# Output normalisations, one GpSimd step and the last down products put in another order (attention + ternary FFN, one core)

## The chip, the cores and the metric

The kernel runs on one core of a Trainium2 chip. A core has five engines with an instruction stream each: TensorE (PE, matrix products), VectorE (DVE), ScalarE (ACT), GpSimd (POOL) and SyncE (SP, which here issues DMAs). An engine works through its stream in order; between engines there are only semaphores. The metric is device time in microseconds, the median of repeated executions.

## The reference

Two batches of 1024 tokens, 256 wide. Attention with a compressive memory, a residual and a layer norm; then a gated FFN (1024 hidden) with ternary weights, a residual and a layer norm. All of it is float32.

```python
x = _layernorm(x + attention(x, Wq, Wk, Wv, memory, memory_norm, memory_weight))
wu, wg, wd = ternary_quant(W_up), ternary_quant(W_gate), ternary_quant(W_down)
up = einsum('bsd,ed->bse', x, wu)
gate = einsum('bsd,ed->bse', x, wg)
hidden = silu(up) * gate
x = _layernorm(x + einsum('bse,de->bsd', hidden, wd))
```

## The kernel before, in words

The first 700 us are projections and attention: 32 steps over (quarter of the queries, head group, batch, half), in which VectorE takes row maxima, ScalarE exponentials and TensorE both products. The change does not touch these.

The FFN works on four chunks g = 0 to 3 of 512 tokens (`CHUNKS`; a chunk is four tiles of 128 tokens). The hidden width is cut into eight pieces of 128, r = 0 to 7 (`ER`). Activations are held as two 16-bit parts, high and low, so each product is run twice. For a piece:

- TensorE makes up and gate (`up_gate`, 8 matmuls of 512 columns, L1282) into banks 0 to 3, two pieces alternating. Piece n may start only when VectorE has made the hidden product of piece n - 2 (`hid_done`).
- ScalarE applies the activation (L683), later it rounds the product of the piece before to 16 bits (`high_hidden`, L626).
- VectorE multiplies activation and gate (`make_hidden`, L916; "product" below). It waits for the activation, for the gate, and for GpSimd to have finished with the product three pieces earlier.
- GpSimd makes the low part (`low_hidden`, L478; "low part" below).

When all eight low parts of a chunk are there, the down products (`down`, L1297, 64 matmuls of 256 columns) fill two banks, each for two token tiles. TensorE's written order is: pieces 0 to 3 of chunk g, the down products of chunk g - 1, the turn of chunk g + 1 (`turn_rows`, L1265), pieces 4 to 7 of chunk g. ScalarE copies the turned chunk out as its high half (`high_pieces`, L618) behind the activation of piece 3, VectorE its low half (`low_pieces`, L901). After the last chunk come its down products alone (`down_last`, L1181), piece after piece over all four tiles.

VectorE adds each pair of tiles of the down products to the residual (`add_down`, L925), takes row sums (`bn_stats`, L866), mean and variance (`bn_aggr`, L869), adds epsilon (L871); GpSimd raises to the power -0.5 (`rsqrt`, L472: "root"); VectorE applies mean and root (`norm_apply`, L877) into one of two output buffers, and SP stores it. The layer norm between attention and FFN goes the same way (`add_attention`, L887, `attention_stats`, `attention_apply`). That of chunk 3 is the last and falls into chunk 1 of the FFN.

The order on every engine is written out by hand, in loops (VectorE's from L1012), where one buffer each of `stat`, `mv` and `rstd` serves all chunks.

Of the kernel before, what the change touches and what calls it, by code (L numbers as in the profile page):

```python
# [31 lines left out]
P = 128  # L32
BATCH, SEQ, DM = 2, 1024, 256
# [9 lines left out]
CHUNKS = BATCH * SEQ // HALF  # L43
TPC = HALF // P
# [19 lines left out]
ER = DE // P  # L64
# [11 lines left out]
def attention_ffn_kernel(nc, x, Wq, Wk, Wv, memory, memory_norm, memory_weight, W_up, W_gate, W_down, out):  # L76
    with ExitStack() as ctx:  # L77
        def sb(name, shape, dt=F32):
            return ctx.enter_context(nc.sbuf_tensor(name, shape, dt))

        def sem(name):
            return ctx.enter_context(nc.semaphore(name))


        xr = sb("xr", [P, BATCH * SEQ // P, DM])
# [43 lines left out]
        downT = kop[:, 0, 0:4, :].rearrange("p h s -> p (h s)").bitcast(BF16).rearrange("p (r d) -> p r d", r=ER)  # L129
# [9 lines left out]
        stat = sb("stat", [P, TPC, 6])  # L139
# [5 lines left out]
        ps = ctx.enter_context(nc.psum_tensor("ps", [P, 8, HALF], F32))  # L145
# [88 lines left out]
        y_done, stat_done, var_done, rstd_done = sem("y_done"), sem("stat_done"), sem("var_done"), sem("rstd_done")  # L234
# [3 lines left out]
        hhi_done, hlo_done = sem("hhi_done"), sem("hlo_done")  # L238
        down_ready, y2_done, yout_done = sem("down_ready"), sem("y2_done"), sem("yout_done")
# [22 lines left out]
        def chunk(g):  # L262

            b, hs = g % 2, g // 2
            return b, hs, slice(TB * b + TPC * hs, TB * b + TPC * (hs + 1))

        def out_parts(g):

            return [slice(0, TPC)] if g + 1 < CHUNKS else [slice(0, 2), slice(2, TPC)]
# [5 lines left out]
        def hidden_piece(g, e, r):  # L275

            if g == 0:
                return (hp_hi, hp_lo)[e][:, r, :]
            return hp[:, g % 2, e, r, :]
# [115 lines left out]
        def _(pool):  # L395
# [74 lines left out]
            def rsqrt(n, sts=slice(0, TPC)):  # L470
                pool.wait_ge(var_done, n + 1)
                pool.tensor_tensor(rstd[:, sts], rstd[:, sts], negexp[:, sts], ALU.pow).then_inc(rstd_done, 1)  # L472

            def low_hidden(g, rs):
                for rr in rs:
                    n = ER * g + rr
                    pool.wait_ge(hhi_done, n + 1)
                    pool.tensor_tensor(hidden_piece(g, 1, rr), hid[n % 3][:, :], hidden_piece(g, 0, rr), ALU.subtract).then_inc(hlo_done, 1)  # L478
# [20 lines left out]

            low_hidden(0, [6, 7])  # L500
            for g in range(1, CHUNKS):
                low_hidden(g, range(0, 2))
                if g == 1:
                    rsqrt(3)
                low_hidden(g, range(2, 5))
                rsqrt(3 + g)
                low_hidden(g, range(5, ER))
            for h, sts in enumerate(out_parts(CHUNKS - 1)):
                rsqrt(2 * CHUNKS - 1 + h, sts)

# [181 lines left out]
        def _(dve):  # L692
            v = nc.vector
# [165 lines left out]
                        dst = downT[:, 4 * (k - 4):4 * (k - 3), :].rearrange("p r d -> p (r d)")  # L859
                    v.tensor_copy(dst, ps[:, k if k < 4 else k - 2, :].bitcast(BF16)).then_inc(tt_copied, 1)  # L860

            def norm_stats(n, y, sts):

                before = 8 * n if n < 8 else 8 * n - 4
                for st in sts:
                    v.bn_stats(stat[:, st, :], y[:, st, :]).then_inc(stat_done, 1)  # L866
                dve.wait_ge(stat_done, before + len(sts))
                for st in sts:
                    v.bn_aggr(mv[:, st, :], stat[:, st, :]).then_inc(stat_done, 1)  # L869
                dve.wait_ge(stat_done, before + 2 * len(sts))  # L870
                v.tensor_scalar(rstd[:, sts.start:sts.stop], mv[:, sts.start:sts.stop, 1], LN_EPS, None, ALU.add).then_inc(var_done, 1)  # L871

            def norm_apply(n, y, dst, done, sts):

                dve.wait_ge(rstd_done, n + 1)  # L875
                for st in sts:
                    v.tensor_scalar(dst[:, st, :], y[:, st, :], mv[:, st, 0:1], rstd[:, st:st + 1],  # L877
                                    ALU.subtract, ALU.mult).then_inc(done, 1)

            def add_attention(g):  # L880

                b, hs, tiles = chunk(g)
                y = xr[:, tiles, :]
                dve.wait_ge(sel_used, (14, 16, 30, QUADS)[g])
                for st in range(TPC):
                    yt = y[:, st, :].rearrange("p (n k) -> p n k", n=NQ)
                    v.scalar_tensor_tensor(out=yt, in0=attn[:, NQ * hs:NQ * (hs + 1), b, st, :], scalar=w1[:, 3:4], in1=yt,  # L887
                                           op0=ALU.mult, op1=ALU.add).then_inc(y_done, 1)

            def attention_stats(g):  # L890
                dve.wait_ge(y_done, TPC * (g + 1))
                norm_stats(g, xr[:, chunk(g)[2], :], range(TPC))

            def attention_apply(g):
                y = xr[:, chunk(g)[2], :]
                norm_apply(g, y, y, z_done, range(TPC))

            def low_pieces(g):
                for kc in range(KC):
                    dve.wait_ge(zhi_done, KC * g + kc + 1)  # L900
                    v.scalar_tensor_tensor(out=zp[:, g % 2, 1, kc, :], in0=ps[:, zbank(g, kc), :], scalar=ZTOP,  # L901
                                           in1=zp[:, g % 2, 0, kc, :], op0=ALU.mult, op1=ALU.subtract).then_inc(zlo_done, 1)

            def make_hidden(n):

                dve.wait_ge(silu_done, n + 1)
                dve.wait_ge(gate_ready, n + 1)
                if n >= 3:
                    dve.wait_ge(hlo_done, n - 2)
                scalar = hscale[:, 2:3]  # L910
                if n < ER:
                    scalar = 0.5 * HID / ZTOP ** 2
                    v.scalar_tensor_tensor(out=silu[n % 2][:, :], in0=silu[n % 2][:, :], scalar=1.0, in1=ps[:, n % 2, :],
                                           op0=ALU.add, op1=ALU.mult).then_inc(swish_done, 1)
                    dve.wait_ge(swish_done, n + 1)
                v.scalar_tensor_tensor(out=hid[n % 3][:, :], in0=ps[:, 2 + n % 2, :], scalar=scalar,  # L916
                                       in1=silu[n % 2][:, :], op0=ALU.mult, op1=ALU.mult).then_inc(hid_done, 1)
# [11 lines left out]
            def out_stats(g, sts):  # L929
                dve.wait_ge(y2_done, 2 * g + sts.stop // 2)  # L930
                norm_stats(CHUNKS + g + (sts.start > 0), xr[:, chunk(g)[2], :], range(sts.start, sts.stop))

            def out_apply(g, sts):
                b, _, tiles = chunk(g)
                if g >= 2:
                    dve.wait_ge(out_done[b], 16)
                norm_apply(CHUNKS + g + (sts.start > 0), xr[:, tiles, :], yout[:, b, :, :], yout_done, range(sts.start, sts.stop))
# [70 lines left out]
            full = slice(0, TPC)  # L1008
# [1 line left out]
            make_hidden(7)  # L1010
            normalize(ITERS - 1, 3)
            for g in range(1, CHUNKS):  # L1012
                make_hidden(ER * g)
                if g == 1:
                    add_attention(3)
                make_hidden(ER * g + 1)
                if g == 1:
                    attention_stats(3)
                for r in (2, 3):
                    make_hidden(ER * g + r)  # L1020
                for h in range(2):
                    add_down(g - 1, h)
                if g == 1:
                    attention_apply(3)
                if g + 1 < CHUNKS:
                    low_pieces(g + 1)
                for r in (4, 5):
                    make_hidden(ER * g + r)
                out_stats(g - 1, full)
                for r in (6, 7):  # L1030
                    make_hidden(ER * g + r)
                out_apply(g - 1, full)
            for h, sts in enumerate(out_parts(CHUNKS - 1)):
                add_down(CHUNKS - 1, h)
                out_stats(CHUNKS - 1, sts)
# [4 lines left out]
        def _(pe):  # L1040
            pe.wait_ge(ident_ready, 2)
            pe.wait_ge(w_in, 48)
            for kc in range(KC):
                for f in range(3):
                    last = pe.transpose(ps[:, kc, P * f:P * (f + 1)], wraw[:, f, P * kc:P * (kc + 1)], identf[:, :])
# [127 lines left out]
            def down_last(g):  # L1173

                pe.wait_ge(y2_done, 2 * g)
                pe.wait_ge(zlo_done, KC * CHUNKS)
                for r in range(ER):
                    pe.wait_ge(hlo_done, ER * g + r + 1)
                    for st in range(TPC):
                        for e in range(2):  # L1180
                            last = pe.matmul(ps[:, 4 + st, 0:DM], hidden_piece(g, e, r)[:, P * st:P * (st + 1)], downT[:, r, :],  # L1181
                                             start=(r == 0 and e == 0), stop=(r == ER - 1 and e == 1))
                        if r == ER - 1 and st % 2:
                            last.then_inc(down_ready, 1)

            def select(i, c):

# [216 lines left out]
```

## Time and profile before

| | us |
|---|---|
| median of 3 runs | 799.44 (798.46 to 800.22) |
| the profiled execution | 799.39 |
| its span | 797.5 |
| TensorE / VectorE / ScalarE / GpSimd busy | 751.7 / 717.5 / 646.8 / 151.2 |

The span runs from the first to the last event of the profile; 1.9 us of the execution lie around it. In a timeline each row has the start, the busy time, the engine, line and operation, output from inputs, and how many instructions are merged. In brackets stands how long the engine had been idle, and who ended that. A row's busy time of a matmul group ends after the last result; the next group starts before that, because matmuls are pipelined.

### The profile page before, as it was taken

To read this page: it belongs to the slowest core of one execution; us is meant where nothing else is said; L and a number is where in the kernel's file an instruction comes from. 1 tells how busy PE (TensorE), PEld (TensorE's weight loads), DVE (VectorE), ACT (ScalarE), POOL (GpSimd) and SP (SyncE) were. 2 spreads that over 40 slices of the span, in tenths; PEclk is the share of its full clock that TensorE was granted. 3 is DMA by queue.
4 is the path that set the end of the run, shared out by engine and by line. 5 is a ranking of instruction groups with operands and counts; after the bars stand their busy time and mean duration, and the time that the engine had idled before them with its cause. 6 is when DMAs were issued, how large, how long until landed. Compare 5 with 4: busy or idle time off the path is not lost. (4 is left out here: it accounts for less than half of the span.)

```text
span 797.5 us, 18204 instructions
## 1 busy us (share of the span) xinstructions
PE 751.7 (94%) x7116; PEld 249.3 (31%) x7116; DVE 717.5 (90%) x878; ACT 646.8 (81%) x1189; POOL 151.2 (19%) x222
## 2 busy tenths in 40 slices
PE   7786899999999999999999999999999999999996
PEld 4533322222222222222222222222222223335554
DVE  4957899999999999999999999999999998677556
ACT  4334599999999999999999999999999998874442
POOL 5413152636100000000000000000000001234444
PEclk9779599999999999999999999999999999999998
DMA  5875302020000001000000000000000000000001
GB/s 154 273 199 126 88 23 76 22 76 23 23 23 23 22 23 38 26 23 22 23 23 22 23 23 23 23 23 23 23 23 22 23 3 2 2 1 1 28 28 53
DMA packets 22165, 33.84 MB, mean 42 GB/s; under 512 B 5760, under 2 KB 17920, under 8 KB 21504
## 3 DMA queue, kind: packets, MB, share of 16 engines
q1 hardware_dynamic: 21104, 27.44, 12.9%
q10 hardware_dynamic: 976, 5.24, 1.8%
q8 instruction: 56, 0.92, 0.5%
q14 instruction: 29, 0.24, 0.1%
HBM read 21.92 MB, written 9.96 MB: 40 GB/s over the span
## 5 line engine op out<-in xcount | busy, mean ns | idle before, releaser
L783 DVE TENSOR_REDUCE mx<-ps 128x1 f32<-128x1024 f32 x512 | 586.9, 1216 | 14.3 <-PE ps L1120 13.9
L654 ACT ACTIVATE prob<-ps 128x512 f32<-128x512 f32 x1024 | 556.4, 597 | 48.6 <-PE ps L1154 35.8
L1168 PE MATMUL ps<-prob,vop 128*32 128x256 f32 x4096 | 327.6, 392 | 9.9 <-ACT acc_sb L643 9.9
L1154 PE MATMUL ps<-qop,kop 51*128 51x512 bf16 x1024 | 310.3, 385 | 1.6 <-DVE attn L810 0.8
L1120 PE MATMUL ps<-kop,qop 48*128 48x512 f16 x1024 | 304.5, 390 | 4.9 <-DMA qop<-q_pieces 2.2
L1168 PEld LDWEIGHTS ps<-prob,vop 128*32 128x32 f32 x4096 | 81.1, 108 | 216.7 <-issue 108.4
L1154 PEld LDWEIGHTS ps<-qop,kop 51*128 51x128 f16 x1024 | 60.5, 94 | 213.9 <-ACT prob L654 180.9
L436 POOL TENSOR_TENSOR mpc<-mx,zeros 128x16 bf16<-128x16 f32 x32 | 7.2, 224 | 498.3 <-DVE mx L783 498.3
L1282 PE MATMUL ps<-qop,upT 128*128 128x512 f16 x256 | 59.5, 380 | 5.5 <-DVE rest L916 5.4
L1120 PEld LDWEIGHTS ps<-kop,qop 48*128 48x128 bf16 x1024 | 53.2, 94 | 15.6 <-issue 9.9
L478 POOL TENSOR_TENSOR prob<-rest,prob 128x512 f16<-128x512 f32 x24 | 28.1, 1181 | 35.4 <-ACT prob L626 35.4
L1282 PEld LDWEIGHTS ps<-qop,upT 128*128 128x128 bf16 x256 | 23.4, 97 | 36.0 <-DVE rest L916 7.2
L683 ACT ACTIVATE elu_e<-ps,hscale 128x512 f32<-128x512 f32 x24 | 16.4, 687 | 17.7 <-PE ps L1282 17.7
L1095 PE MATMUL ps<-prob,WT 128*128 128x512 f32 (+1 forms) x48 | 26.6, 692 | 3.9 <-ACT prob L525 2.0
L916 DVE SCALAR_TENSOR_TENSOR rest<-ps,hscale,elu_e 128x512 f32<-128x512 f32 x24 | 17.7, 747 | 11.0 <-ACT elu_e L683 5.9
L925 DVE SCALAR_TENSOR_TENSOR xr<-ps,hscale,xr 128x512 f32<-128x512 f32 x8 | 6.0, 750 | 18.1 <-PE ps L1297 15.8
L643 ACT ACTIVATE acc_sb<-ps 128x512 f32<-128x512 f32 x32 | 19.3, 605 | 2.3 <-PE ps L1168 2.3
L626 ACT ACTIVATE prob<-rest 128x512 f16<-128x512 f32 x24 | 15.0, 624 | 6.0 <-DVE rest L916 6.0
L1191 PE MATMUL ps<-identf,acc_sb 112*128 112x112 f32 x128 | 19.2, 272 | 0.0
L1060 PE MATMUL ps<-memd,sig 128*128 128x130 f32 x64 | 15.0, 379 | 3.6 <-issue 2.3
L525 ACT ACTIVATE prob<-ps 128x512 f32<-128x512 f32 x8 | 4.7, 600 | 14.9 <-PE ps L1072 14.9
L427 POOL TENSOR_TENSOR xr<-xr,amem 128x256 f32<-128x256 f32 x16 | 11.5, 726 | 27.8 <-DVE amem L753 27.8
(117 smaller groups left out, 426.2 us busy)
## 6 DMA issues: line engine op xcount, KB each, us to landing
qop<-q_pieces SPq DMA_DIRECT2D x64, 192.0 KB, 3.2
q_pieces<-pcs SPq DMA_DIRECT2D x16, 192.0 KB, 4.7
q_pieces<-upT SPq DMA_DIRECT2D x16, 192.0 KB, 3.4
xr<-in_L_attn_x SPq DMA_DIRECT2D x4, 512.0 KB, 5.7
k_pieces<-pck SPq DMA_DIRECT2D x12, 128.0 KB, 2.4
kop<-k_pieces SPq DMA_DIRECT2D x4, 384.0 KB, 4.9
out<-kop SPq DMA_DIRECT2D x3, 512.0 KB, 2.9
fraw<-in_L_ffn_W_up ACTq DMA_DIRECT2D x1, 1024.0 KB, 7.2
```

What stands on the lines that cost most here:

```text
L478: pool.tensor_tensor(hidden_piece(g, 1, rr), hid[n % 3][:, :], hidden_piece(g, 0, rr), ALU.subtract).then_inc(hlo_done, 1)
L643: nc.scalar.activation(acc_sb[:, c % 2, :], ps[:, ACC, :], ACT.Copy).then_inc(acc_saved, 1)
L654: nc.scalar.activation(prob[:, t % PSLOTS, :], ps[:, 4 + slot_of(t) % 3, :], ACT.Exp, scale=SCALE).then_inc(prob_done, 1)
L683: nc.scalar.activation(silu[r % 2][:, :], ps[:, r % 2, :], ACT.Silu, scale=hscale[:, 4:5]).then_inc(silu_done, 1)
L783: v.tensor_reduce(mx[:, c % 2, p:p + 1], ps[:, 2 * (p % 2):2 * (p % 2) + 2, :], AX.XY, ALU.max, negate=True).then_inc(max_done, 1)
L916: v.scalar_tensor_tensor(out=hid[n % 3][:, :], in0=ps[:, 2 + n % 2, :], scalar=scalar, in1=silu[n % 2][:, :], op0=ALU.mult, op1=ALU.mult). ...
L1095: last = pe.matmul(ps[0:np_, proj_bank(ch, j), :], WT[:, kc, P * j:P * j + np_], xT[:, kc, ch % 2, :], start=(kc == 0), stop=(kc == KC - 1))
L1120: last = pe.matmul(ps[:, 2 * (p % 2) + half, :], qop[rows, c, j, P * st:P * (st + 1)], kop[rows, b, HG * hg + j, :], start=True, stop=True)
L1154: pe.matmul(ps[:, 4 + slot_of(t) % 3, :], kop[rows, b, HG * hg + j, key:key + P], qop[rows, c, j, :], start=True, stop=True).then_inc(scor ...
L1168: last = pe.matmul(ps[VW * j:VW * (j + 1), ACC, cols], vop[:, b, key_tile(t), HG * hg + j, :], prob[:, t % PSLOTS, cols], start=(group == ...
L1191: last = pe.transpose(ps[:, MISC, SEL0 + SELW * st:SEL0 + SELW * (st + 1)], acc_sb[0:SELW, c % 2, P * st:P * (st + 1)], identf[0:SELW, 0:S ...
L1282: last = pe.matmul(ps[:, 2 * w + r % 2, :], upT[:, w, kc, P * r:P * (r + 1)], zp[:, g % 2, e, kc, :], start=(kc == 0 and e == 0), stop=(kc ...
```

## The change

It has four parts.

1. VectorE, chunks 1 to 3: the row sums of the chunk before are taken in two halves, one after piece 4 and one after piece 5; mean, variance and epsilon follow after piece 6. The application (`out_apply`) no longer follows piece 7: it stands behind piece 3 of the next chunk, ahead of `add_down`; for chunk 2 it still stands behind chunk 3's piece 7.
2. VectorE, chunk 1: `add_attention(3)`, its statistics and its application stood behind products 0, 1 and behind the two `add_down`; now they stand together behind product 3, ahead of `add_down`.
3. GpSimd: the root of that layer norm stands behind low part 2 (it was behind 1); the roots of the outputs stand behind low part 5 (behind 4).
4. TensorE: `down_last` takes pieces 0 to 3 for all four tiles, then pieces 4 to 7 for tiles 0 and 1, then for tiles 2 and 3; the first pair is announced after 48 of the 64 matmuls.

```diff
--- before.py
+++ after.py
@@ -499,12 +499,12 @@
 
             low_hidden(0, [6, 7])
             for g in range(1, CHUNKS):
-                low_hidden(g, range(0, 2))
+                low_hidden(g, range(0, 3))
                 if g == 1:
                     rsqrt(3)
-                low_hidden(g, range(2, 5))
+                low_hidden(g, range(3, 6))
                 rsqrt(3 + g)
-                low_hidden(g, range(5, ER))
+                low_hidden(g, range(6, ER))
             for h, sts in enumerate(out_parts(CHUNKS - 1)):
                 rsqrt(2 * CHUNKS - 1 + h, sts)
 
@@ -859,16 +859,24 @@
                         dst = downT[:, 4 * (k - 4):4 * (k - 3), :].rearrange("p r d -> p (r d)")
                     v.tensor_copy(dst, ps[:, k if k < 4 else k - 2, :].bitcast(BF16)).then_inc(tt_copied, 1)
 
-            def norm_stats(n, y, sts):
-
-                before = 8 * n if n < 8 else 8 * n - 4
+            def sum_rows(y, sts):
+
                 for st in sts:
                     v.bn_stats(stat[:, st, :], y[:, st, :]).then_inc(stat_done, 1)
+
+            def close_stats(n, sts):
+
+                before = 8 * n if n < 8 else 8 * n - 4
                 dve.wait_ge(stat_done, before + len(sts))
                 for st in sts:
                     v.bn_aggr(mv[:, st, :], stat[:, st, :]).then_inc(stat_done, 1)
                 dve.wait_ge(stat_done, before + 2 * len(sts))
                 v.tensor_scalar(rstd[:, sts.start:sts.stop], mv[:, sts.start:sts.stop, 1], LN_EPS, None, ALU.add).then_inc(var_done, 1)
+
+            def norm_stats(n, y, sts):
+
+                sum_rows(y, sts)
+                close_stats(n, sts)
 
             def norm_apply(n, y, dst, done, sts):
 
@@ -929,6 +937,11 @@
             def out_stats(g, sts):
                 dve.wait_ge(y2_done, 2 * g + sts.stop // 2)
                 norm_stats(CHUNKS + g + (sts.start > 0), xr[:, chunk(g)[2], :], range(sts.start, sts.stop))
+
+            def out_sums(g, h):
+
+                dve.wait_ge(y2_done, 2 * g + 2)
+                sum_rows(xr[:, chunk(g)[2], :], range(2 * h, 2 * h + 2))
 
             def out_apply(g, sts):
                 b, _, tiles = chunk(g)
@@ -1010,26 +1023,26 @@
             make_hidden(7)
             normalize(ITERS - 1, 3)
             for g in range(1, CHUNKS):
-                make_hidden(ER * g)
+                for r in range(4):
+                    make_hidden(ER * g + r)
                 if g == 1:
                     add_attention(3)
-                make_hidden(ER * g + 1)
-                if g == 1:
                     attention_stats(3)
-                for r in (2, 3):
-                    make_hidden(ER * g + r)
+                    attention_apply(3)
+                else:
+                    out_apply(g - 2, full)
                 for h in range(2):
                     add_down(g - 1, h)
-                if g == 1:
-                    attention_apply(3)
                 if g + 1 < CHUNKS:
                     low_pieces(g + 1)
-                for r in (4, 5):
-                    make_hidden(ER * g + r)
-                out_stats(g - 1, full)
-                for r in (6, 7):
-                    make_hidden(ER * g + r)
-                out_apply(g - 1, full)
+                make_hidden(ER * g + 4)
+                out_sums(g - 1, 0)
+                make_hidden(ER * g + 5)
+                out_sums(g - 1, 1)
+                make_hidden(ER * g + 6)
+                close_stats(CHUNKS + g - 1, range(TPC))
+                make_hidden(ER * g + 7)
+            out_apply(CHUNKS - 2, full)
             for h, sts in enumerate(out_parts(CHUNKS - 1)):
                 add_down(CHUNKS - 1, h)
                 out_stats(CHUNKS - 1, sts)
@@ -1174,14 +1187,15 @@
 
                 pe.wait_ge(y2_done, 2 * g)
                 pe.wait_ge(zlo_done, KC * CHUNKS)
-                for r in range(ER):
-                    pe.wait_ge(hlo_done, ER * g + r + 1)
-                    for st in range(TPC):
-                        for e in range(2):
-                            last = pe.matmul(ps[:, 4 + st, 0:DM], hidden_piece(g, e, r)[:, P * st:P * (st + 1)], downT[:, r, :],
-                                             start=(r == 0 and e == 0), stop=(r == ER - 1 and e == 1))
-                        if r == ER - 1 and st % 2:
-                            last.then_inc(down_ready, 1)
+                for rs, sts in ((range(0, 4), range(TPC)), (range(4, ER), range(0, 2)), (range(4, ER), range(2, TPC))):
+                    for r in rs:
+                        pe.wait_ge(hlo_done, ER * g + r + 1)
+                        for st in sts:
+                            for e in range(2):
+                                last = pe.matmul(ps[:, 4 + st, 0:DM], hidden_piece(g, e, r)[:, P * st:P * (st + 1)], downT[:, r, :],
+                                                 start=(r == 0 and e == 0), stop=(r == ER - 1 and e == 1))
+                    if rs.stop == ER:
+                        last.then_inc(down_ready, 1)
 
             def select(i, c):
```

VectorE in chunk 1, before: from product 0 (`rest<-`) on, with `add_attention` (`xr<-attn`), the statistics and the application (`xr<-xr,mv,rstd`).

```order
L916 SCALAR_TENSOR_TENSOR rest<-ps,hscale,elu_e 128x512
L887 SCALAR_TENSOR_TENSOR xr<-attn,w,xr 128x256 x4
L916 SCALAR_TENSOR_TENSOR rest<-ps,hscale,elu_e 128x512
L866 BN_STATS stat<-xr 128x6 x4
L869 BN_AGGR mv<-stat 128x2 x4
L871 TENSOR_SCALAR rstd<-mv 128x4
L916 SCALAR_TENSOR_TENSOR rest<-ps,hscale,elu_e 128x512 x2
L925 SCALAR_TENSOR_TENSOR xr<-ps,hscale,xr 128x512 x2
L877 TENSOR_SCALAR xr<-xr,mv,rstd 128x256 x4
L901 SCALAR_TENSOR_TENSOR qop<-ps,qop 128x512 x2
L916 SCALAR_TENSOR_TENSOR rest<-ps,hscale,elu_e 128x512 x2
```

The same place after the change.

```order
L924 SCALAR_TENSOR_TENSOR rest<-ps,hscale,elu_e 128x512 x4
L895 SCALAR_TENSOR_TENSOR xr<-attn,w,xr 128x256 x4
L865 BN_STATS stat<-xr 128x6 x4
L872 BN_AGGR mv<-stat 128x2 x4
L874 TENSOR_SCALAR rstd<-mv 128x4
L885 TENSOR_SCALAR xr<-xr,mv,rstd 128x256 x4
L933 SCALAR_TENSOR_TENSOR xr<-ps,hscale,xr 128x512 x2
L909 SCALAR_TENSOR_TENSOR qop<-ps,qop 128x512 x2
L924 SCALAR_TENSOR_TENSOR rest<-ps,hscale,elu_e 128x512
```

The four products stand together, and 13 instructions of the layer norm stand between product 3 and the two `add_down` (`xr<-ps,hscale,xr`).

VectorE from product 4 of a chunk to the next chunk's `add_down`, before; `kop<-` is the output buffer.

```order
L916 SCALAR_TENSOR_TENSOR rest<-ps,hscale,elu_e 128x512 x2
L866 BN_STATS stat<-xr 128x6 x4
L869 BN_AGGR mv<-stat 128x2 x4
L871 TENSOR_SCALAR rstd<-mv 128x4
L916 SCALAR_TENSOR_TENSOR rest<-ps,hscale,elu_e 128x512 x2
L877 TENSOR_SCALAR kop<-xr,mv,rstd 128x256 x4
L916 SCALAR_TENSOR_TENSOR rest<-ps,hscale,elu_e 128x512 x4
L925 SCALAR_TENSOR_TENSOR xr<-ps,hscale,xr 128x512 x2
```

The same place after the change.

```order
L924 SCALAR_TENSOR_TENSOR rest<-ps,hscale,elu_e 128x512
L865 BN_STATS stat<-xr 128x6 x2
L924 SCALAR_TENSOR_TENSOR rest<-ps,hscale,elu_e 128x512
L865 BN_STATS stat<-xr 128x6 x2
L924 SCALAR_TENSOR_TENSOR rest<-ps,hscale,elu_e 128x512
L872 BN_AGGR mv<-stat 128x2 x4
L874 TENSOR_SCALAR rstd<-mv 128x4
L924 SCALAR_TENSOR_TENSOR rest<-ps,hscale,elu_e 128x512 x5
L885 TENSOR_SCALAR kop<-xr,mv,rstd 128x256 x4
L933 SCALAR_TENSOR_TENSOR xr<-ps,hscale,xr 128x512 x2
```

The statistics are spread over products 4 to 7, and the application moved past the next chunk's products 0 to 3.

## Rows read from the trace of the kernel before

**Rows 1.** Page, busy time and share of the span of each engine.

```profile
PE 751.7 (94%) x7116; PEld 249.3 (31%) x7116; DVE 717.5 (90%) x878; ACT 646.8 (81%) x1189; POOL 151.2 (19%) x222
```

**Rows 2.** Windows, one stretch: its length, busy us by engine, PEclk, DMA share, GB/s.

```profile
729.00:745.00 16.00, 14.55 (x71) 6.59 (x70) 13.37 (x27) 10.29 (x17) 8.93 (x8) 1.00 0.10 34
```

**Rows 3.** Timeline of TensorE: start, busy us, line, output from inputs, count, idle before.

```profile
716.79 1.90 PE L1282 MATMUL ps<-qop,upT 128*128 128x512 f16 x8 [1.25 <-DVE rest L916]
...
719.93 1.90 PE L1282 MATMUL ps<-qop,upT 128*128 128x512 f16 x8 [1.24 <-DVE rest L916]
...
721.67 0.27 PE L1297 MATMUL ps<-kop,fraw 128*128 128x256 bf16 x1
...
729.53 7.07 PE L1282 MATMUL ps<-qop,upT 128*128 128x512 f16 x32
...
741.66 3.63 PE L1282 MATMUL ps<-qop,upT 128*128 128x512 f16 x16 [1.28 <-DVE rest L916]
...
745.12 7.15 PE L1297 MATMUL ps<-kop,prob 128*128 128x256 bf16 x64
...
752.98 7.07 PE L1282 MATMUL ps<-qop,upT 128*128 128x512 f16 x32
...
768.58 7.15 PE L1297 MATMUL ps<-kop,prob 128*128 128x256 bf16 x64
...
775.57 7.07 PE L1282 MATMUL ps<-qop,upT 128*128 128x512 f16 x32
...
782.47 7.15 PE L1181 MATMUL ps<-kop,prob 128*128 128x256 bf16 x64
```

**Rows 4.** Timeline of ScalarE, two rows of chunk 1.

```profile
713.97 1.28 ACT L683 ACT_TABLE_LOAD   x1
...
729.29 1.08 ACT L618 ACTIVATE qop<-ps 128x512 f16<-128x512 f32 x2 [6.13 <-PE ps L1265]
```

**Rows 5.** Timeline of VectorE, chunk 1, and one product of chunk 3 (last row).

```profile
716.65 2.56 DVE L887 SCALAR_TENSOR_TENSOR xr<-attn,w,xr 128x256 f32<-128x256 f32 x4
...
719.80 1.39 DVE L866 BATCH_NORM_STATS2 stat<-xr 128x6 f32<-128x256 f32 x4
...
721.64 0.17 DVE L871 TENSOR_SCALAR rstd<-mv 128x4 f32<-128x4 f32 x1
...
728.86 0.75 DVE L925 SCALAR_TENSOR_TENSOR xr<-ps,hscale,xr 128x512 f32<-128x512 f32 x1 [2.74 <-PE ps L1297]
...
729.52 1.37 DVE L877 TENSOR_SCALAR xr<-xr,mv,rstd 128x256 f32<-128x256 f32 x4
...
730.81 1.28 DVE L901 SCALAR_TENSOR_TENSOR qop<-ps,qop 128x512 f16<-128x512 f32 x2
...
732.01 0.74 DVE L916 SCALAR_TENSOR_TENSOR rest<-ps,hscale,elu_e 128x512 f32<-128x512 f32 x1
...
733.92 1.39 DVE L866 BATCH_NORM_STATS2 stat<-xr 128x6 f32<-128x256 f32 x4
...
737.36 3.58 DVE L877 TENSOR_SCALAR kop<-xr,mv,rstd 128x256 f32<-128x256 f32 x4
...
779.28 0.75 DVE L916 SCALAR_TENSOR_TENSOR rest<-ps,hscale,elu_e 128x512 f32<-128x512 f32 x1 [0.97 <-PE ps L1282]
```

**Rows 6.** Timeline of GpSimd, chunk 1.

```profile
717.47 1.46 POOL L478 TENSOR_TENSOR prob<-rest,prob 128x512 f16<-128x512 f32 x1 [2.29 <-ACT prob L626]
...
721.89 1.01 POOL L472 TENSOR_TENSOR rstd<-rstd,negexp 128x4 f32<-128x4 f32 x1
...
733.60 1.17 POOL L478 TENSOR_TENSOR prob<-rest,prob 128x512 f16<-128x512 f32 x1 [0.56 <-ACT prob L626]
```

**Rows 7.** Timeline of VectorE after the last down products.

```profile
789.23 0.75 DVE L925 SCALAR_TENSOR_TENSOR xr<-ps,hscale,xr 128x512 f32<-128x512 f32 x1 [2.26 <-PE ps L1181]
...
791.16 0.74 DVE L925 SCALAR_TENSOR_TENSOR xr<-ps,hscale,xr 128x512 f32<-128x512 f32 x1
...
794.16 0.74 DVE L877 TENSOR_SCALAR kop<-xr,mv,rstd 128x256 f32<-128x256 f32 x2 [0.34 <-POOL rstd L472]
```

## The prediction

> **What bounds the kernel now.** I read the page's busy shares first, then the windows of the last 100 us, then the timelines of TensorE and of the engine that each of its gaps names. TensorE is busy for 94% of the span [rows 1], so only its remaining gaps, and what follows its last matmul, can be shortened by moving work. The change touches the FFN, from about 714 us on. There the granted clock is 1.00, the 2.4 GHz level, also where TensorE waits now and then [rows 2]. Without a wait four pieces take 782.47 - 775.57 = 6.90 us, so one piece takes 1.725 us [rows 3]. Against this ruler the gaps are:
>
> - Piece 2 of chunk 1 starts at 716.79 and piece 3 at 719.93, 3.14 us later, which is 1.41 too many. The releaser is VectorE's product [rows 3]. VectorE had `add_attention(3)` of 2.56 us, 716.65 to 719.21, between the products 0 and 1 [rows 5].
> - Pieces 4 to 7 of chunk 1 with 0 to 3 of chunk 2 run from 729.53 to 745.12, 15.59 us instead of 2 x 6.90 = 13.80. That is 1.79 too many, mostly in the gap of 1.28 before 741.66 that VectorE's product ends [rows 3]. In front of these products stand the statistics from 733.92 and the application of 3.58 us from 737.36 [rows 5]. From chunk 2 to 3 it is 15.60 (752.98 to 768.58); behind chunk 3 there is no gap, because its down products come next.
> - The wait just before piece 2 of chunk 1 (1.25 us) has another cause: ScalarE loads an activation table at 713.97 for 1.28 us ahead of the first activation [rows 3, 4]. No edit touches it.
>
> After the last matmul the end is a chain: `add_down` of pair 0 at 789.23, its statistics, `add_down` of pair 1 only at 791.16, then statistics, root, and the last application at 794.16 [rows 7]. TensorE's 64 matmuls begin at 782.47 and are 7.15 us long [rows 3]. One takes 0.27 [rows 3], so they step by (7.15 - 0.27)/63 = 0.109, and the 64th ends at 789.62. Pair 1 is ready then, but VectorE is still with pair 0, whose last matmul was the 60th, ended at 789.17.
>
> **Part by part.** No instruction is added or removed on any engine; all costs are waits.
>
> Part 2, `add_attention(3)` out of the products. Product 1 now starts where `add_attention` did, 716.65, and ends near 717.4. Piece 3 then starts at 716.79 + 1.73 = 718.52 instead of 719.93. This gives 1.41, provided that the layer norm, now a chain between product 3 and product 4, isn't late. That chain, with durations as they stand beside GpSimd [rows 5, 6]: product 3 starts 0.08 us after its gate's end, as at 779.28 (the group from 775.57 steps by 1.725, and a piece's own last result is out 1.90 after its start) [rows 3, 5]. That is 718.52 + 1.90 + 0.08 = 720.50. `add_attention` comes 0.66 later, as one instruction of this length follows another from 728.86 to 729.52: 721.16. Then 2.56 for it, 0.03 to the next instruction, 2.01 for the statistics (719.80 to 721.81), 0.08 + 1.01 for the root, 0.10 back, 1.29 for the application (729.52 to 730.81), 0.66 for each of two `add_down`, 1.20 for `low_pieces` (to 732.01) and 0.75 for product 4: 10.35 in all, so 731.51. The down products start 1.74 after piece 3 and piece 4 another 7.86 later (721.67 to 729.53), at 728.12; piece 6, which needs product 4, at 728.12 + 3.45 = 731.57 [rows 3]. So the chain arrives with 0.06 us to spare, about what a semaphore takes. Behind the application, which waits for the root, both `add_down`, `low_pieces` and product 4 are queued on VectorE, and for product 4 TensorE waits: there any delay would be paid in full. The two things it could wait for besides are early: the second half of the down products (728.86 - 1.41 = 727.45) and ScalarE's copies of the next chunk (729.29 + 1.08 - 1.41 = 728.96) [rows 4, 5]. 2.56 is the harsher value, because GpSimd's 1.46 from 717.47 lay beside it [rows 6]; now low part 2 lies there for a shorter time. So the cost lies between 0 and some tenths, and I take 0.1. Part 3's root behind low part 2 costs nothing: low part 2 ends near 722 (product 2 at 719.5, ScalarE busy with the next activation first, then half of 1.08 and 1.17 [rows 4, 6]), long before the statistics are there at 725.8. Low part 3 can't block the root any more; it has to wait for ScalarE behind the chunk copies.
>
> Part 1, the boundaries. A product takes 0.66 of VectorE's time and half of the row sums some 0.70 (733.92, 1.39 for four, with a low part beside them at 733.60) [rows 5, 6]. Together that is 1.36, and a piece comes every 1.725: VectorE was idle 0.97 before the product at 779.28 [rows 5]. Mean, variance and epsilon add 0.62 (721.19 to 721.81) behind product 6. The root there holds up low parts 6 and 7 by 1.01, and the product that waits for low part 6 comes three pieces after it. So each product starts on its gate, and TensorE keeps its 1.725. The application behind product 3 takes 3.58 at most [rows 5] and lies beside 7.0 us of down products; the first `add_down` may come later, the second, which decides, does not. SP's stores move back by half a chunk; their buffer is used again two chunks on, so nobody waits. The whole 1.79 goes at two boundaries: 3.58. The row sums can cost something only if they take over 1.07 us per half.
>
> Part 4, the end. The 48th matmul ends at 782.47 + 47 x 0.109 + 0.27 = 787.86, so pair 0 starts at 787.92 with the 0.06 us between 789.17 and 789.23 [rows 3, 7]. Its `add_down` and statistics hold VectorE for 791.16 - 789.23 = 1.93 us [rows 7], so pair 1 starts at 789.85 instead of 791.16, and all that follows it, the store included, keeps its length. This gives 1.31. If TensorE had to wait for a low part it would give less. It now wants piece 7's at 782.47 + 32 x 0.109 + 12 x 0.109 = 787.27. The product of piece 7 starts about 782.72, and with 0.75 for it, ScalarE's 0.54 and GpSimd's 1.17 the low part could be there at 785.2, with a root of 1.01 in its way at 786.2 [rows 4 to 6]. Hence 0 for that.
>
> The sum: 1.41 + 3.58 + 1.31 - 0.1 = 6.2 us. From the profiled execution's 799.39 that is 793.2. It stands 0.05 from the median of the runs shown, so nothing is corrected.
>
> **The rivals.**
>
> 1. The layer norm's chain in chunk 1 is late. It has no reserve, and it has instructions that suffer beside GpSimd: the application takes 1.37 at 729.52 and 3.58 at 737.36, where low parts run [rows 5]. At 3.58, and with the root one low part (1.17 [rows 6]) later, product 4 is 3.4 us later; halfway it is 1.7, and I price it so: 794.9, at worst 796.6. Against it: low part 3 is held back by ScalarE until the copies are out, so nothing runs on GpSimd there. The Trainium skill, "SBUF — State Buffer", section "Who interferes with whom", says that a VectorE instruction with two SBUF inputs or in a two-port mode and a GpSimd instruction exclude each other for the whole length of whichever began first. The trace agrees with 2.56 us for `add_attention` where GpSimd began within it [rows 5, 6]; by that rule the application pays only if a low part has begun, and this rival would need one there.
> 2. The boundaries don't close, because the statistics behind products 5 and 6 make products 6 and 7 late, or the chunk's end waits for something else. Then the 3.58 stay: 796.8. Against it stands the 0.97 of idle time per piece.
> 3. The end gives nothing: tiles 0 and 1 are finished early, but TensorE waits for the low parts of pieces 6 and 7, or pair 0's statistics make pair 1 as late as before. 794.5.
> 4. Slower: GpSimd stretches everything that now stands beside its low parts as it did the application, by 3.58/1.37 = 2.6. Half of the row sums take 1.83 instead of 0.70, so product and sums need 2.49 per piece against 1.725: 0.76 twice and some 0.5 at the mean, 2.0 less 0.7 of reserve (product 4 of chunk 3 ends at 779.28 - 1.725 + 0.75 = 778.3, piece 6 starts at 779.02), in three chunks 3.9. The chain in chunk 1 grows by 2.2 for the application and 1.6 x 2.01 = 3.2 for the statistics. Together 9.3 against 6.2, which gives 802.5. It decides from a stretch of about 2.3, where the loss passes 6.2 + 1.6. Against it: the row sums took 1.39 at 719.80 and at 733.92, the latter wholly beside a low part [rows 5, 6].
>
> **How the numbers follow.** What a measurement of this kernel can tell from no change is 0.2%, 1.6 us: faster is below 797.8. The forecast, 793.2, has 0.70; rival 1 0.13, rival 2 0.07, rival 3 0.06, rival 4 0.04. Runs of the kernel scatter by 0.9 to either side, so the forecast's own range is 792.0 to 794.4. Rival 3 and most of rival 1 belong to the range, which is then 792.0 to 796.0; rival 2, rival 4 and the worst of rival 1 stay out. The first four cases are faster, except where small losses add up: 0.94 faster, 0.03 the same, 0.03 slower.
>
> **What would show it.** In TensorE's timeline after the change, piece 3 of chunk 1 begins 1.73 us after piece 2; pieces 4 to 7 with 0 to 3 of the next chunk form one row of 64 matmuls of some 14.0 us without an idle bracket, twice. The wait of 1.25 before piece 2 is still there. On VectorE the layer norm's application follows the start of `add_attention` by some 5.8 us, ahead of both `add_down`; the output's application is shorter than 3.58 or as long, and no TensorE row names it. At the end `add_down` of pair 1 starts about 0.2 us after the last matmul, and 1.93 after that of pair 0. I am wrong if product 4 of chunk 1 makes TensorE wait over half a microsecond at piece 6, if a boundary keeps a gap, or if pair 0 starts later than 5.5 us after the first of the last 64 matmuls.

## The result, and the profile after

The changed kernel takes 794.22 us (median of 4, 793.71 to 794.88) against 799.43 (798.46 to 800.22): ratio 0.9929, interval 0.9917 to 0.9941. The forecast was 793.2. The gain is 5.2 us, a microsecond short of the 6.2 worked out.

The FFN did what the working says. TensorE's timeline after the change, from piece 2 of chunk 1 on (L1296 is up and gate, L1311 and L1195 the down products; the down products of chunk 0 are left out):

```profile
712.72 0.55 PE L1205 MATMUL ps<-identf,acc_sb 112*128 112x112 f32 x4
713.11 3.62 PE L1296 MATMUL ps<-qop,upT 128*128 128x512 f16 x16
717.98 3.63 PE L1296 MATMUL ps<-qop,upT 128*128 128x512 f16 x16 [1.26 <-DVE rest L924]
...
729.31 13.98 PE L1296 MATMUL ps<-qop,upT 128*128 128x512 f16 x64
743.12 7.15 PE L1311 MATMUL ps<-kop,prob 128*128 128x256 bf16 x64
...
750.98 13.98 PE L1296 MATMUL ps<-qop,upT 128*128 128x512 f16 x64
764.79 7.15 PE L1311 MATMUL ps<-kop,prob 128*128 128x256 bf16 x64
...
778.69 7.15 PE L1195 MATMUL ps<-kop,prob 128*128 128x256 bf16 x64
```

Pieces 2 and 3 of chunk 1 are one row of 16 matmuls where there were two rows with a gap [rows 3]. Both boundaries are one row of 64 without a bracket, 729.31 to 743.12 = 13.81 us against 15.59 before. Only the gap of 1.26 before piece 2 is left, the one of ScalarE's table load [rows 4].

VectorE in chunk 1, from product 3 to product 4, both halves of the row sums, and one output application:

```profile
721.70 0.75 DVE L924 SCALAR_TENSOR_TENSOR rest<-ps,hscale,elu_e 128x512 f32<-128x512 f32 x1 [0.97 <-PE ps L1296]
722.37 2.32 DVE L895 SCALAR_TENSOR_TENSOR xr<-attn,w,xr 128x256 f32<-128x256 f32 x4
724.73 1.41 DVE L865 BATCH_NORM_STATS2 stat<-xr 128x6 f32<-128x256 f32 x4
...
727.87 1.38 DVE L885 TENSOR_SCALAR xr<-xr,mv,rstd 128x256 f32<-128x256 f32 x4 [1.12 <-POOL rstd L472]
729.17 1.40 DVE L933 SCALAR_TENSOR_TENSOR xr<-ps,hscale,xr 128x512 f32<-128x512 f32 x2
730.49 1.28 DVE L909 SCALAR_TENSOR_TENSOR qop<-ps,qop 128x512 f16<-128x512 f32 x2
731.69 0.74 DVE L924 SCALAR_TENSOR_TENSOR rest<-ps,hscale,elu_e 128x512 f32<-128x512 f32 x1
732.35 0.74 DVE L865 BATCH_NORM_STATS2 stat<-xr 128x6 f32<-128x256 f32 x2
...
733.70 0.74 DVE L865 BATCH_NORM_STATS2 stat<-xr 128x6 f32<-128x256 f32 x2
...
744.05 1.97 DVE L885 TENSOR_SCALAR kop<-xr,mv,rstd 128x256 f32<-128x256 f32 x4
```

Two low parts of GpSimd beside these:

```profile
722.07 1.16 POOL L478 TENSOR_TENSOR prob<-rest,prob 128x512 f16<-128x512 f32 x1 [0.57 <-ACT prob L626]
...
733.38 1.17 POOL L478 TENSOR_TENSOR prob<-rest,prob 128x512 f16<-128x512 f32 x1 [0.56 <-ACT prob L626]
```

The chain of the layer norm stands whole between product 3 and both `add_down`; VectorE waits 1.12 us for the root in it. Product 4 ends at 732.43. Piece 6 may start at 729.31 + 3.45 = 732.76, so about 0.3 us is to spare. The output application beside the down products takes 1.97 us where it took 3.58 [rows 5].

The end on VectorE:

```profile
784.13 0.75 DVE L933 SCALAR_TENSOR_TENSOR xr<-ps,hscale,xr 128x512 f32<-128x512 f32 x1 [1.20 <-PE ps L1195]
...
786.06 0.74 DVE L933 SCALAR_TENSOR_TENSOR xr<-ps,hscale,xr 128x512 f32<-128x512 f32 x1
...
789.07 0.74 DVE L885 TENSOR_SCALAR kop<-xr,mv,rstd 128x256 f32<-128x256 f32 x2 [0.34 <-POOL rstd L472]
```

Pair 0 starts 784.13 - 778.69 = 5.44 us after the first of the last 64 matmuls (6.76 before [rows 3, 7]), pair 1 another 1.93 later, and the last application again 3.01 after that.

Where is the microsecond, then? Take as a mark the turn of the last attention sums on TensorE (L1191 before, L1205 after), which lies ahead of every edit. Before, it stands at 711.53, in the profile after at 712.72 (first row above):

```profile
711.53 0.55 PE L1191 MATMUL ps<-identf,acc_sb 112*128 112x112 f32 x4
```

From there to the end of the span it is 85.97 us before and 79.68 after: 6.29 less. The other 1.19 were lost in the 712 us in which the two programs have the same instructions. The experiments had to say whether that is scatter.

### The profile page after: what moved, and what is told of

The parts are those of the page before. It is cut to its first block, busy times and chain, and to the rows that moved or that the text cites. A ratio compares the mean times of both kernels' runs of the same rounds, so it can differ in the third digit from the quotient of the medians.

```text
span 792.4 us, 18204 instructions
## 1 busy us (share of the span) xinstructions
PE 751.3 (95%) x7116; PEld 249.7 (32%) x7116; DVE 714.7 (90%) x878; ACT 646.1 (82%) x1189; POOL 151.2 (19%) x222
## 4 chain that ended last, share of the span: by engine, by line
PE 77%; DVE 11%; ACT 6%; issue 3%; DMA 2%; POOL 0%; SPq 0%; POOLq 0%; ACTq 0%; DVEq 0%
PE ps L1181 31%; PE ps L1167 18%; PE ps L1133 11%; DVE mx L783 9%; PE ps L1296 7%; PE ps L1108 3%; PE ps L1311 3%; ACT acc_sb L643 2%; PE ps L1205 2%; ACT prob L654 2%; PE ps L1085 1%; PE ps L1195 1%; DMA q_pieces<-pcs 1%; DMA xr<-in_L_attn_x 1%; ACT tern L530 0%
## 5 line engine op out<-in xcount | busy, mean ns | idle before, releaser
L1296 PE MATMUL ps<-qop,upT 128*128 128x512 f16 x256 | 58.7, 380 | 1.4 <-DVE rest L924 1.3
L1296 PEld LDWEIGHTS ps<-qop,upT 128*128 128x128 bf16 x256 | 23.8, 98 | 30.6 <-issue 3.3
L924 DVE SCALAR_TENSOR_TENSOR rest<-ps,hscale,elu_e 128x512 f32<-128x512 f32 x24 | 17.9, 750 | 15.9 <-PE ps L1296 10.3
L1205 PE MATMUL ps<-identf,acc_sb 112*128 112x112 f32 x128 | 19.1, 272 | 0.0
L1205 PEld LDWEIGHTS ps<-identf,acc_sb 112*128 112x128 f32 x128 | 12.7, 140 | 12.8 <-ACT prob L654 12.4
L464 POOL TENSOR_SCALAR tern<-fraw,wscale 128x2048 bf16<-128x2048 f32 x3 | 16.3, 5447 | 0.0
```

The source lines that it names most:

```text
L1205: last = pe.transpose(ps[:, MISC, SEL0 + SELW * st:SEL0 + SELW * (st + 1)], acc_sb[0:SELW, c % 2, P * st:P * (st + 1)], identf[0:SELW, 0:S ...
L1296: last = pe.matmul(ps[:, 2 * w + r % 2, :], upT[:, w, kc, P * r:P * (r + 1)], zp[:, g % 2, e, kc, :], start=(kc == 0 and e == 0), stop=(kc ...
```

## The experiments

Each was timed in five rounds against the kernel before. "FFN part" is the time from the mark to the end of the span, in one profile. Spans are printed to 0.1 us, so these numbers are good to some 0.05 us.

| kernel | mark | FFN part | less than before | ratio (95%) |
|---|---|---|---|---|
| before | 711.53 | 85.97 | | |
| after | 712.72 | 79.68 | 6.29 | 0.9929 (0.9917 to 0.9941) |
| 1 whole, again | 711.03 | 79.67 | 6.30 | 0.9925 (0.9906 to 0.9944) |
| 2 part 1 alone | 711.51 | 82.39 | 3.58 | 0.9951 (0.9934 to 0.9968) |
| 3 part 2 alone | 711.25 | 84.55 | 1.42 | 0.9979 (0.9968 to 0.9990) |
| 4 part 4 alone | 712.65 | 84.65 | 1.32 | 0.9981 (0.9970 to 0.9992) |
| 5 whole, old roots | 710.48 | 79.72 | 6.25 | 0.9926 (0.9902 to 0.9950) |
| 6 whole, longer chain | 712.90 | 80.70 | 5.27 | 0.9932 (0.9913 to 0.9950) |
| 7 whole, table early | 712.71 | 78.29 | 7.68 | 0.9894 (0.9874 to 0.9914) |

**1. The changed kernel once more.** No edit.

> The changed kernel once more, to settle where the missing microsecond went. The FFN, counted from TensorE's turn of the last attention sums (L1191 before, L1205 after) to the end of the span, shrank from 85.97 to 79.68 us, 6.29, but the span only by 5.1, since that turn came 1.19 us later than before. Theory A: the 1.19 is scatter between executions in the loads and the clock of the first 35 us, which the change does not touch; then another profile has the turn anywhere between 711.5 and 713, the FFN part again 79.7 +- 0.1, and five rounds give a gain near 5.2 to 6.3 as the scatter falls. Theory B: the changed program is slower at its head by itself; then the turn stands at 712.7 again, and the gain is 5.1 to 5.2.

Median 794.27 us against 800.71. The FFN part is the same (79.67 and 79.68), and the mark of the same program stands 1.69 us earlier. The difference is there at the first scores already. TensorE's row of them, in the profile after:

```profile
10.56 2.55 PE L1108 MATMUL ps<-prob,WT 128*64 128x512 f32 x4
...
32.47 1.04 PE L1133 MATMUL ps<-kop,qop 48*128 48x512 f16 x4 [2.85 <-DMA qop<-q_pieces]
```

and in this run:

```profile
10.38 1.93 PE L1108 MATMUL ps<-prob,WT 128*64 128x512 f32 x4
...
31.08 1.04 PE L1133 MATMUL ps<-kop,qop 48*128 48x512 f16 x4 [2.27 <-DMA qop<-q_pieces]
```

Of the 1.39 us by which they differ, 0.18 are there at the first projections, 0.62 is the length of those, and 0.58 the wait for the scores' operands from memory. In the kernel before this row stands at 31.28, 680.25 ahead of the mark, as it does after. So theory A holds: the missing microsecond is scatter of the first 32 us. What makes it there is not settled. The granted clock was 1.00, the 2.4 GHz level, from 10.3 to 14 us in both runs, so the clock, which the expectation names beside the loads, does not make the 0.62 of the projections.

**2. Part 1 alone.** VectorE's loop against the kernel before, cut at the dots (the roots of the outputs also stand behind low part 5, not shown):

```diff
                 for r in (2, 3):
                     make_hidden(ER * g + r)
+                if g > 1:
+                    out_apply(g - 2, full)
                 for h in range(2):
                     add_down(g - 1, h)
...
-                for r in (4, 5):
-                    make_hidden(ER * g + r)
-                out_stats(g - 1, full)
-                for r in (6, 7):
-                    make_hidden(ER * g + r)
-                out_apply(g - 1, full)
+                make_hidden(ER * g + 4)
+                out_sums(g - 1, 0)
+                make_hidden(ER * g + 5)
+                out_sums(g - 1, 1)
+                make_hidden(ER * g + 6)
+                close_stats(CHUNKS + g - 1, range(TPC))
+                make_hidden(ER * g + 7)
+            out_apply(CHUNKS - 2, full)
```

> Part 1 alone (row sums spread over pieces 4 to 7, output applications behind product 3, output roots behind low part 5); the layer norm of chunk 3 and the last down products as before. Theory A: both boundary gaps close, the FFN part falls by 3.5 to 3.6 us, to 82.4, the 3.14 us step from piece 2 to piece 3 of chunk 1 stays. Rival (the parts depend on each other): without part 2 VectorE's chain in chunk 1 is as before, and a gap of up to 1.4 us stays at the first boundary; 2 us.

3.58 us, as the working had it. TensorE:

```profile
719.91 1.90 PE L1299 MATMUL ps<-qop,upT 128*128 128x512 f16 x8 [1.24 <-DVE rest L924]
...
729.51 13.98 PE L1299 MATMUL ps<-qop,upT 128*128 128x512 f16 x64
...
751.18 13.98 PE L1299 MATMUL ps<-qop,upT 128*128 128x512 f16 x64
```

The gap before piece 3 is still there and both boundaries are closed: the parts don't depend on each other.

**3. Part 2 alone.** VectorE's loop against the kernel before (the root also stands behind low part 2, not shown):

```diff
-                make_hidden(ER * g)
-                if g == 1:
-                    add_attention(3)
-                make_hidden(ER * g + 1)
-                if g == 1:
-                    attention_stats(3)
-                for r in (2, 3):
-                    make_hidden(ER * g + r)
+                for r in range(4):
+                    make_hidden(ER * g + r)
+                if g == 1:
+                    add_attention(3)
+                    attention_stats(3)
+                    attention_apply(3)
                 for h in range(2):
                     add_down(g - 1, h)
-                if g == 1:
-                    attention_apply(3)
```

> Part 2 alone, with its root behind low part 2; outputs and last down products as before. Theory A: piece 3 of chunk 1 starts 1.73 us after piece 2, the FFN part falls by 1.4 us, to 84.55, the boundary gaps of 0.3 and 1.44 us stay. Rival (it is only shifted): product 4 is late by as much as product 1 was, TensorE waits at piece 6 instead, 0 to 0.5 us are left.

1.42 us. TensorE has the pieces 2 and 3 in one row, the next group without a gap at piece 6, and the boundary's gap where it was:

```profile
716.50 3.63 PE L1278 MATMUL ps<-qop,upT 128*128 128x512 f16 x16 [1.25 <-DVE rest L916]
...
727.83 7.07 PE L1278 MATMUL ps<-qop,upT 128*128 128x512 f16 x32
735.06 3.61 PE L1278 MATMUL ps<-qop,upT 128*128 128x512 f16 x16 [0.17 <-DVE rest L916]
739.96 3.63 PE L1278 MATMUL ps<-qop,upT 128*128 128x512 f16 x16 [1.28 <-DVE rest L916]
```

**4. Part 4 alone.** `down_last` as in the change, all else as before.

> Part 4 alone: the last down products by pairs of tiles. Theory A: add_down of pair 0 starts 5.45 us after the first of the last 64 matmuls instead of 6.76, that of pair 1 1.93 later, and the FFN part falls by 1.3 us, to 84.66. Rival (the low parts are late): TensorE waits for piece 7's low part, which came later than now in the order before; the 64 matmuls take longer than 7.15 us and less than 0.8 us is gained.

1.32 us. The first of the last 64 matmuls (TensorE) and the two `add_down` (VectorE):

```profile
783.59 7.15 PE L1182 MATMUL ps<-kop,prob 128*128 128x256 bf16 x64
```

```profile
789.03 0.75 DVE L925 SCALAR_TENSOR_TENSOR xr<-ps,hscale,xr 128x512 f32<-128x512 f32 x1 [0.94 <-PE ps L1182]
...
790.96 0.74 DVE L925 SCALAR_TENSOR_TENSOR xr<-ps,hscale,xr 128x512 f32<-128x512 f32 x1
```

5.44 and 1.93 us, and the matmuls are as long as before. The three parts add up to 3.58 + 1.42 + 1.32 = 6.32, the whole is 6.29 to 6.30.

**5. The roots where they were.** The whole change without part 3; the edit is against the changed kernel:

```diff
-                low_hidden(g, range(0, 3))
+                low_hidden(g, range(0, 2))
                 if g == 1:
                     rsqrt(3)
-                low_hidden(g, range(3, 6))
+                low_hidden(g, range(2, 5))
                 rsqrt(3 + g)
-                low_hidden(g, range(6, ER))
+                low_hidden(g, range(5, ER))
```

> The whole change but for part 3: the roots stand behind low parts 1 and 4, as before. Theory A: part 3 is worth nothing in time; low part 5 comes later, yet no product that TensorE waits for needs it earlier; the FFN part stays 79.7 us. As low part 2 now waits behind the root, add_attention has no low part beside it and takes 1.66 us instead of 2.32, and product 4 of chunk 1 comes some 0.6 earlier. Rival (the root ahead of low part 5 is needed): GpSimd stands still until the variance is there, low parts 5 to 7 come over 1 us later, VectorE's product 0 of the next chunk waits for low part 5, or the last down products for low part 7: 0.3 to 1 us slower.

The FFN part is 79.72, so part 3 is worth 0.05 us at most. But the expectation of product 4 failed. VectorE in chunk 1:

```profile
720.13 1.66 DVE L895 SCALAR_TENSOR_TENSOR xr<-attn,w,xr 128x256 f32<-128x256 f32 x4
...
724.97 2.21 DVE L885 TENSOR_SCALAR xr<-xr,mv,rstd 128x256 f32<-128x256 f32 x4 [1.12 <-POOL rstd L472]
...
729.61 0.74 DVE L924 SCALAR_TENSOR_TENSOR rest<-ps,hscale,elu_e 128x512 f32<-128x512 f32 x1
...
736.08 0.75 DVE L924 SCALAR_TENSOR_TENSOR rest<-ps,hscale,elu_e 128x512 f32<-128x512 f32 x1 [1.11 <-POOL prob L478]
```

and GpSimd there:

```profile
723.93 1.01 POOL L472 TENSOR_TENSOR rstd<-rstd,negexp 128x4 f32<-128x4 f32 x1 [4.67 <-DVE rstd L874]
724.90 1.16 POOL L478 TENSOR_TENSOR prob<-rest,prob 128x512 f16<-128x512 f32 x1
```

TensorE from piece 4 of chunk 1 on:

```profile
727.06 13.98 PE L1296 MATMUL ps<-qop,upT 128*128 128x512 f16 x64
```

`add_attention` takes 1.66 us as expected, but low part 2, which waits behind the root, now begins with the application and stretches it from 1.38 to 2.21. Product 4 starts 2.55 us after piece 4 (727.06) instead of 2.38, later and not earlier. The price only moved from one instruction of the chain to another. Product 4 ends at 730.35 and piece 6 may start at 727.06 + 3.45 = 730.51, so half of the reserve is gone: that is what part 3 is good for in this place, and why it doesn't show in the time. The rival's mechanism shows too: product 0 of chunk 2 waits 1.11 us for low part 5. It ends at 736.83 and piece 2 starts at 727.06 + 6 x 1.725 = 737.41, so TensorE doesn't see it.

**6. A longer chain.** Against the changed kernel; `spare` is a tile of its own:

```diff
+                if g == 3:
+                    for st in range(TPC):
+                        v.bn_stats(spare[:, st, :], xr[:, chunk(g)[2], :][:, st, :])
                 norm_stats(g, xr[:, chunk(g)[2], :], range(TPC))
```

> The whole change, with the four row sums of chunk 3's layer norm computed twice in chunk 1 (the first time into a tile that nobody reads): 1.4 us more of VectorE between product 3 and product 4. In the changed kernel product 4 ends at 732.43 and piece 6 could start at 729.31 + 3.45 = 732.76, so 0.3 us is to spare. Theory A (the chain of chunk 1 has next to no reserve): TensorE waits 1.1 us at piece 6, the FFN part is 80.8. Rival (the down products cover the chain): under 0.3 us. Second rival (all of chunk 1 is late, products 5 to 7 too): 1.4 us or more.

1.03 us slower in the FFN part (80.70). TensorE:

```profile
729.48 3.62 PE L1300 MATMUL ps<-qop,upT 128*128 128x512 f16 x16
733.96 10.53 PE L1300 MATMUL ps<-qop,upT 128*128 128x512 f16 x48 [0.87 <-DVE rest L928]
```

VectorE, the added row sums and those of the chain:

```profile
724.90 1.41 DVE L903 BATCH_NORM_STATS2 spare<-xr 128x6 f32<-128x256 f32 x4
726.22 1.39 DVE L866 BATCH_NORM_STATS2 stat<-xr 128x6 f32<-128x256 f32 x4
```

Piece 6 starts 4.48 us after piece 4 instead of 3.45. Of the 1.32 us that the row sums add (one group to the next), 0.3 were reserve. This is the tightest place of the changed kernel, as the prediction said of its rival 1.

**7. The table load earlier.** ScalarE, against the changed kernel:

```diff
-                    if n == ER:
-                        high_hidden(n - 1)
                     nc.scalar.activation(silu[r % 2][:, :], ps[:, r % 2, :], ACT.Silu,
                                          scale=hscale[:, 4:5]).then_inc(silu_done, 1)
-                    if n > ER:
-                        high_hidden(n - 1)
+                    high_hidden(n - 1)
```

> The whole change, and on ScalarE the first activation of chunk 1 ahead of the rounding of chunk 0's last product, so that the table load is issued while ScalarE waits for that product. Theory A: the load runs at 713 instead of 715.2, the first activation ends near 715, and the gap of 1.26 us before piece 2 of chunk 1 closes; the FFN part falls by 1.4 to 78.25. Rival (the load waits with its activation for the up product, or low part 7 becomes late by the later rounding): under 0.5 us.

The FFN part is about 1.4 us shorter, the last gap closes, and the kernel takes 791.37 us against 799.72: 0.9894 (0.9874 to 0.9914). It was not timed beside the changed kernel, and the second interval of that one, 0.9906 to 0.9944, overlaps this one; that it is the faster of the two rests on the FFN part. ScalarE and TensorE:

```profile
712.96 1.28 ACT L681 ACT_TABLE_LOAD   x1
714.25 0.69 ACT L681 ACTIVATE elu_e<-ps,hscale 128x512 f32<-128x512 f32 x1
714.84 0.62 ACT L626 ACTIVATE fraw<-rest 128x512 f16<-128x512 f32 x1
```

```profile
713.10 7.07 PE L1293 MATMUL ps<-qop,upT 128*128 128x512 f16 x32
```

The load fills the time in which ScalarE had waited for chunk 0's last product, and pieces 0 to 3 of chunk 1 are one row. The first activation also no longer stands behind the rounding of 0.62 us; the run doesn't separate the two shares.

## Why the prediction was right

- **The layer norm out of the products**: forecast 1.41 less 0.1 for a late chain, measured 1.42. The chain was costed with `add_attention` at 2.56; it took 2.32, so 0.3 us were to spare instead of 0.06 and the 0.1 wasn't paid. That the chain has hardly any reserve is shown by experiment 6.
- **The boundaries**: forecast 3.58, measured 3.58 alone (experiment 2) and in the whole. Half the row sums took 0.74 where 0.70 was worked out, also the half from 733.70, which lies wholly beside the low part from 733.38. So rival 4, in which GpSimd stretches them to 1.83, is out.
- **The end**: forecast 1.31, measured 1.32 (experiment 4). Pair 0 starts 5.44 us after the first matmul, as worked out (5.45). One term on the way was read off the wrong row: ScalarE's 0.54 is half of a chunk copy, its rounding takes 0.62 (experiment 7). It changes nothing, since the low part of piece 7 had a microsecond to spare.
- **The roots**: forecast 0, measured 0.05 at most (experiment 5).
- **The sum**: 6.2 forecast, 6.3 in the FFN part of the two profiles. What was off is the step from there to the time: the working took the profiled execution of before as it stood, and the first comparison came out 1.0 us short of it. The second gave 800.71 - 794.27 = 6.4. The executions differ by more than a microsecond in their first 32 us, and the interval of the first comparison is 4.7 to 6.6 us, so its median can't tell 5.2 from 6.3.
- **Rival 1** did not come true, but its mechanism exists, as experiment 5 shows: beside a low part the application takes 2.21 us instead of 1.38. By the Trainium skill, "SBUF — State Buffer", section "Who interferes with whom", a VectorE instruction with two SBUF inputs and a GpSimd instruction that reads SBUF exclude each other, and the one that comes second waits for the whole of the first. In the profile after, low part 2 ran from 722.07 to 723.23 and `add_attention` began at 722.37, so it would be 0.86 longer; 2.32 against 1.66 is 0.66. The direction agrees; the amount is less than the rule gives, and the measured one decides.

## What to carry to other kernels

Find the stage's own pace first (here 1.725 us per piece from a stretch without a gap); each gap is then the difference to that pace, and such differences added up to within 0.1 us. Work of an engine that the pacing engine waits for belongs where the pacing engine has other work, here the down products, and its length there has to be compared with that cover, since nothing warns when the reserve is 0.3 us. When a change moves one stage, compare that stage in both profiles from a mark ahead of every edit, and not only the whole times.

## What the runs showed of the hardware

- The first 32 us of the same program differ by 1.4 us between two executions (row of the first scores at 31.08 and 32.47); the four first projections took 1.93 to 3.02 us over the profiles of this study. The stretch from the first scores to the mark is 679.5 to 680.5 us in the nine profiles (680.25 in that of before and in that of after).
- A table load of 1.28 us runs ahead of the activation that needs it, while that one's operand is not there yet: it began at 712.96, and the up product of that piece began only at 713.10 (experiment 7).
- Epsilon, one instruction over 128x4 values, takes 0.17 us by itself and 0.48 beside a low part (735.82, with GpSimd's from 735.11):

```profile
735.82 0.48 DVE L874 TENSOR_SCALAR rstd<-mv 128x4 f32<-128x4 f32 x1
```
